# The orders of three engines inside a half of a Fourier layer, written out call by call

**Profiler page.** One profiled execution on the slowest core, in us unless ns is written; L12 is line 12 of the kernel. 1 busy time (PEld: TensorE's weight loads), 2 busy tenths in 40 slices (PEclk: granted clock), 3 DMA queues, 4 the chain that ended last, 5 costly groups with the idle time before them and its releaser, 6 DMA issues. The chain is left out here.

```text
span 1474.8 us, 45373 instructions
## 1 busy us (share of the span) xinstructions
PE 1324.1 (90%) x20004; PEld 565.9 (38%) x20004; DVE 987.7 (67%) x1257; ACT 638.2 (43%) x840; POOL 296.3 (20%) x425
## 2 busy tenths in 40 slices
PE   5879889899899898899878829999999999999998
PEld 2524334244244243343332214544444444443332
DVE  3378888887888887888768946443653537446563
ACT  0234445445354444454455515434443335444533
POOL 5536226045053062161330030000000000000000
PEclk9999999999999999999899959999999999999999
DMA  6644646546455456365543143001001010000000
GB/s 100 183 89 127 157 109 179 136 124 187 95 148 162 107 159 157 91 165 139 136 131 68 12 69 73 2 2 30 2 2 30 2 30 2 2 1 1 16 8 22
DMA packets 112372, 119.96 MB, mean 81 GB/s; under 512 B 67248, under 2 KB 96256, under 8 KB 110898
## 3 DMA queue, kind: packets, MB, share of 16 engines
q1 hardware_dynamic: 89858, 77.95, 21.7%
q0 software_dynamic: 16480, 38.44, 10.2%
q10 hardware_dynamic: 5840, 0.66, 0.5%
HBM read 75.96 MB, written 35.80 MB: 76 GB/s over the span
## 5 line engine op out<-in xcount | busy, mean ns | idle before, releaser
L468 ACT ACTIVATE r<-ps 128x2048 f32<-128x2048 f32 x128 | 240.3, 1877 | 273.4 <-PE ps L797 272.9
L592 DVE STREAM_TRANSPOSE rt<-r 128x2048 f32<-128x2048 f32 x128 | 291.4, 2278 | 2.7 <-ACT r L468 1.7
L1451 ACT ACTIVATE e<-ps_tok 128x512 f32<-128x512 f32 x336 | 170.7, 615 | 219.3 <-PE ps_tok L1521 218.5
L797 PE MATMUL ps<-field,tab 24*64 24x512 f32 x2048 | 149.6, 640 | 20.6 <-ACT r L468 15.3
L607 DVE STREAM_TRANSPOSE field<-ps 128x1024 f32<-128x1024 f32 x128 | 157.5, 1230 | 8.7 <-PE ps L786 7.7
L1539 PE MATMUL ps_tok<-e,kept 128*64 128x512 f32 x672 | 160.4, 603 | 1.6 <-ACT e L1451 1.5
L1521 PE MATMUL ps_tok<-ft 64*128 64x512 f32 x672 | 159.4, 606 | 0.7 <-ACT ft L1409 0.7
L1178 DVE STREAM_TRANSPOSE turned_e<-e 128x1024 f32<-128x1024 f32 x120 | 139.0, 1213 | 16.2 <-ACT e L1451 15.8
L387 POOL DMA_DIRECT2D wch<-in_fwt x96 | 56.9, 593 | 403.5 <-PE ps L752 390.7
L825 PE MATMUL ps<-rt,gsel 128*32 128x512 f32 x1024 | 130.4, 629 | 6.8 <-DVE qacc L601 3.2
L395 POOL TENSOR_SCALAR wch<-wch,tab 128x384 f32<-128x384 f32 x96 | 120.7, 1257 | 63.5 <-DMA wch<-in_fwt 61.8
(11 more groups left out here) (203 smaller groups left out, 1196.7 us busy)
## 6 DMA issues: line engine op xcount, KB each, us to landing
wch<-in_fwt POOLq DMA_DIRECT2D x96, 192.0 KB, 3.1
wch<-in_fwt POOLq DMA_DIRECT2D x192, 96.0 KB, 3.3
modes_scratch<-zo SPq DMA_DIRECT2D x96, 192.0 KB, 2.9
rs<-new_modes_scratch SPq DMA_DIRECT2D x72, 192.0 KB
new_modes_scratch<-rr SPq DMA_DIRECT2D x24, 432.0 KB
zt<-modes_scratch SPq DMA_DIRECT2D x16, 576.0 KB, 8.6
fi<-kept SPq DMA_DIRECT2D x80, 64.0 KB, 2.0
zt<-modes_scratch SPq DMA_DIRECT2D x16, 288.0 KB
```

Of the source, the lines that this page charges most:

```text
L468: nc.scalar.activation(r[:, n % 2, :, :], ps[:, 0:4, :], ACT.Relu).then_inc(r_ok, 1)
L592: v.transpose(rt[:, n % 3, :, :], r[:, n % 2, :, :]).then_inc(rt_ok, 1)
L797: last = mm(ps[64 * j:64 * j + 64, q, :].rearrange("p (xo n) -> p xo n", xo=8), db[rows, :], src, start=True, stop=True)
L1451: nc.scalar.activation(e[:, n % 6, 512 * h:512 * h + 512], ps[:, S_BANKS[n % 3][h], :], ACT.Exp).then_inc(exp_ok, 1)
```

**Starting point.**

| | us |
|---|---|
| time, median of 3 runs | 1483.17 |
| lowest and highest | 1476.07, 1484.5 |
| time of the profiled execution | 1476.62 |
| its span in the profile | 1474.8 |
| TensorE busy | 1324.1 (90%) |
| VectorE busy | 987.7 (67%) |
| ScalarE busy | 638.2 (43%) |
| GpSimd busy | 296.3 (20%) |

**Reference program.**

```python
def fourier_layer(x, fw_i):
    x_ft = jnp.fft.rfft2(x, s=(M, N), norm='ortho')
    w_lo = fw_i[0, ..., 0] + 1j * fw_i[0, ..., 1]
    w_hi = fw_i[1, ..., 0] + 1j * fw_i[1, ..., 1]
    lo = jnp.einsum('bixy,ioxy->boxy', x_ft[:, :, :M1, :M2], w_lo)      # M1 = M2 = 12 modes
    hi = jnp.einsum('bixy,ioxy->boxy', x_ft[:, :, -M1:, :M2], w_hi)
    out_ft = jnp.zeros(x_ft.shape, dtype=x_ft.dtype)
    out_ft = out_ft.at[:, :, :M1, :M2].set(lo)
    out_ft = out_ft.at[:, :, -M1:, :M2].set(hi)
    return jnp.fft.irfft2(out_ft, s=(M, N), norm='ortho')

for i in range(L):                                                      # L = 4
    x1 = fourier_layer(h, fw[i])
    x1 = jax.nn.relu(conv1x1(x1, w1_w[i], w1_b[i]))
    x1 = conv1x1(x1, w2_w[i], w2_b[i])
    h = h + x1
h = conv1x1(jax.nn.relu(conv1x1(h, q1_w, q1_b)), q2_w, q2_b)
```

**Patch.** The loops that built the order of a pair by conditions on its number are replaced by written-out lists for ScalarE, VectorE and TensorE: one for each of the first six halves, one for the seventh, and a short loop for the eighth. The computation, tiles and DMA lists are the same. On ScalarE the evacuations stand at new places:

```diff
+            for phase in range(PHASES - 2):
+                n, p, c = 2 * PHASE * phase, PHASE * phase, MODES * (phase + 1)
+                rectified(n)
+                if phase >= 1:
+                    modes_evac(p - 2)
+                rectified(n + 1)
+                if phase >= 1:
+                    modes_evac(p - 1)
+                rectified(n + 2)
+                rectified(n + 3)
+                rectified(n + 4)
+                modes_evac(p)
+                mixed_evac(c)
...
+                rectified(n + 13)
+                rectified(n + 14)
+                modes_evac(p + 5)
+                rectified(n + 15)
+            n, p, c = 2 * FULL, FULL, MODES * (PHASES - 1)
+            rectified(n)
+            modes_evac(p - 2)
+            rectified(n + 1)
+            modes_evac(p - 1)
...
```

On VectorE:

```diff
+            for phase in range(PHASES - 2):
+                n, p, c = 2 * PHASE * phase, PHASE * phase, MODES * (phase + 1)
+                if phase >= 1:
+                    transposed(n - 1)
+                    modes_y_evac(n - 1)
+                if phase >= 1:
+                    bias_add(c)
+                transposed(n)
+                field_evac(n + 2)
+                if phase >= 1:
+                    q_add(p - 1)
+                transposed(n + 1)
+                modes_y_evac(n)
+                field_evac(n + 3)
+                modes_y_evac(n + 1)
+                transposed(n + 2)
+                q_add(p)
+                field_evac(n + 4)
+                modes_y_evac(n + 2)
+                modes_add(c)
+                field_evac(n + 5)
+                modes_y_evac(n + 3)
+                modes_add(c + 1)
+                transposed(n + 3)
+                modes_add(c + 2)
+                transposed(n + 4)
...
+                field_evac(n + 13)
+                q_add(p + 4)
+                transposed(n + 10)
+                modes_y_evac(n + 10)
+                transposed(n + 11)
+                modes_y_evac(n + 11)
+                field_evac(n + 14)
+                transposed(n + 12)
+                q_add(p + 5)
+                field_evac(n + 15)
+                modes_y_evac(n + 12)
+                transposed(n + 13)
+                modes_y_evac(n + 13)
+                transposed(n + 14)
+                q_add(p + 6)
+                field_evac(n + 16)
+                modes_y_evac(n + 14)
+                field_evac(n + 17)
+            n, p, c = 2 * FULL, FULL, MODES * (PHASES - 1)
+            transposed(n - 1)
+            modes_y_evac(n - 1)
+            field_evac(n + 2)
+            bias_add(c)
+            transposed(n)
+            transposed(n + 1)
+            field_evac(n + 3)
+            q_add(p - 1)
+            field_evac(n + 4)
+            transposed(n + 2)
+            q_add(p)
...
```

On TensorE the waits that stood inside `inverse_x`, `new_modes` and `to_q` are set by the list, `inverse_x` of a coming round stands further ahead, and `modes_forward` of a round stands at new places:

```diff
-                if n >= 6 and n % 2 == 0 and n // 2 - 3 < FULL:
-                    pe.wait_ge(x_ev, n // 2 - 1 if fresh(n // 2 - 1) else n // 2 - 2)
...
-            def new_modes(pair, a_done):
+            def new_modes(pair):
                 pe.wait_ge(t_ev, 2 * pair + 2)
-                pe.wait_ge(a_ev, a_done)
                 if pair >= 1:
...
-                if forward(2 * pair + 1):
-                    pe.wait_ge(t_ev, 2 * pair + 2)
...
+            for phase in range(PHASES - 2):
+                n, p, c = 2 * PHASE * phase, PHASE * phase, MODES * (phase + 1)
                 inverse_y(n)
-                if forward(n - 1):
-                    if now:
-                        pe.wait_ge(sp_ok, now[0] + 1)
-                    modes_forward(n - 1)
-                if 0 <= pair - 2 < FULL and pair % PHASE != 1:
-                    new_modes(pair - 2, n + 2)
-                early = FULL < pair < FULL + PHASE
-                if early:
+                pe.wait_ge(a_ev, n + 2)
+                if phase >= 1:
+                    new_modes(p - 2)
+                inverse_y(n + 1)
+                if phase >= 1:
+                    pe.wait_ge(x_ev, p - 1)
+                inverse_x(n + 2)
+                if phase >= 1:
+                    pe.wait_ge(t_ev, n)
+                    to_q(p - 1)
+                pe.wait_ge(a_ev, n + 3)
+                if phase >= 1:
+                    new_modes(p - 1)
+                    pe.wait_ge(q_ad, p)
+                modes_forward(n)
+                inverse_y(n + 2)
+                if phase >= 1:
+                    pe.wait_ge(x_ev, p)
+                inverse_x(n + 3)
+                modes_forward(n + 1)
+                inverse_y(n + 3)
+                pe.wait_ge(t_ev, n + 2)
+                to_q(p)
+                inverse_x(n + 4)
+                pe.wait_ge(q_ad, p + 1)
+                modes_forward(n + 2)
+                inverse_y(n + 4)
+                pe.wait_ge(t_ev, n + 3)
+                add_modes(c)
+                inverse_x(n + 5)
+                pe.wait_ge(sp_ok, c + 1)
+                modes_forward(n + 3)
+                pe.wait_ge(a_ev, n + 6)
+                new_modes(p)
+                pe.wait_ge(t_ev, n + 4)
+                add_modes(c + 1)
+                pe.wait_ge(r_ok, n + 5)
+                mix(c)
+                pe.wait_ge(x_ev, p + 1)
+                inverse_x(n + 6)
+                add_modes(c + 2)
+                pe.wait_ge(zc_ev, c + 1)
+                inverse_y(n + 5)
+                pe.wait_ge(sp_ok, c + 3)
+                to_q(p + 1)
+                pe.wait_ge(r_ok, n + 6)
+                mix(c + 1)
+                out_modes(c)
+                pe.wait_ge(q_ad, p + 2)
+                modes_forward(n + 4)
+                mix(c + 2)
+                inverse_x(n + 7)
+                pe.wait_ge(t_ev, n + 5)
+                add_modes(c + 3)
+                pe.wait_ge(zc_ev, c + 3)
+                pe.wait_ge(zo_ev, c + 1)
+                inverse_y(n + 6)
...
+                inverse_y(n + 11)
+                add_modes(c + 11)
+                inverse_x(n + 13)
+                pe.wait_ge(sp_ok, c + 12)
+                to_q(p + 4)
+                pe.wait_ge(r_ok, n + 12)
+                mix(c + 10)
+                out_modes(c + 9)
+                pe.wait_ge(q_ad, p + 5)
+                modes_forward(n + 10)
+                pe.wait_ge(zc_ev, c + 11)
+                pe.wait_ge(zo_ev, c + 10)
+                inverse_y(n + 12)
+                pe.wait_ge(a_ev, n + 14)
+                new_modes(p + 4)
+                modes_forward(n + 11)
+                pe.wait_ge(r_ok, n + 13)
+                out_modes(c + 10)
+                mix(c + 11)
+                pe.wait_ge(x_ev, p + 5)
+                inverse_x(n + 14)
+                out_modes(c + 11)
+                pe.wait_ge(t_ev, n + 12)
+                to_q(p + 5)
+                pe.wait_ge(zo_ev, c + 12)
+                inverse_y(n + 13)
+                inverse_x(n + 15)
+                pe.wait_ge(q_ad, p + 6)
+                modes_forward(n + 12)
+                inverse_y(n + 14)
+                modes_forward(n + 13)
+                pe.wait_ge(a_ev, n + 16)
+                new_modes(p + 5)
+                inverse_y(n + 15)
+                pe.wait_ge(t_ev, n + 14)
+                to_q(p + 6)
+                pe.wait_ge(x_ev, p + 6)
+                inverse_x(n + 16)
+                pe.wait_ge(q_ad, p + 7)
+                modes_forward(n + 14)
+                inverse_x(n + 17)
+                modes_forward(n + 15)
+            n, p, c = 2 * FULL, FULL, MODES * (PHASES - 1)
+            inverse_y(n)
+            pe.wait_ge(a_ev, n + 2)
+            new_modes(p - 2)
+            inverse_y(n + 1)
+            pe.wait_ge(x_ev, p - 1)
+            inverse_x(n + 2)
+            pe.wait_ge(t_ev, n)
+            to_q(p - 1)
+            pe.wait_ge(a_ev, n + 3)
+            new_modes(p - 1)
+            inverse_y(n + 2)
+            pe.wait_ge(x_ev, p)
+            inverse_x(n + 3)
+            inverse_x(n + 4)
+            inverse_y(n + 3)
+            to_q(p)
+            inverse_x(n + 5)
+            inverse_y(n + 4)
+            pe.wait_ge(q_ad, p + 1)
+            add_modes(c)
+            inverse_x(n + 6)
+            add_modes(c + 1)
+            pe.wait_ge(r_ok, n + 5)
+            mix(c)
+            add_modes(c + 2)
+            pe.wait_ge(zc_ev, c + 1)
+            inverse_y(n + 5)
+            pe.wait_ge(sp_ok, c + 3)
+            to_q(p + 1)
+            pe.wait_ge(r_ok, n + 6)
+            mix(c + 1)
+            out_modes(c)
+            pe.wait_ge(q_ad, p + 2)
+            add_modes(c + 3)
+            mix(c + 2)
+            inverse_x(n + 7)
+            pe.wait_ge(zc_ev, c + 3)
+            pe.wait_ge(zo_ev, c + 1)
+            inverse_y(n + 6)
+            add_modes(c + 4)
+            inverse_x(n + 8)
+            add_modes(c + 5)
+            pe.wait_ge(r_ok, n + 7)
+            out_modes(c + 1)
+            mix(c + 3)
+            out_modes(c + 2)
+            inverse_x(n + 9)
...
+            for pair in range(FULL + PHASE, PAIRS * L):
```

(205 more changed lines are left out.)

67 lines of the change are left out of this document (66 added, 1 removed).

**Estimate beforehand.** The prediction took TensorE, the engine with least room, to bound the six halves with a forward transform. Its terms, 20 us there plus 6 in the seventh half, made 26 us (1.8%): 1458 us, range 1436 to 1482.

**After the run.**

| | before | after |
|---|---|---|
| time, median, us | 1482.12 (4 runs) | 1463.4 (4 runs, 1462.33 to 1465.24) |
| profiled execution, us | 1476.62 | 1465.24 |
| first to last rectifier of the operator, us | 763.0 | 749.2 |
| six halves with a forward transform, us | 610.9 | 597.2 |
| seventh half, us | 95.5 | 93.9 |

The account below looks back on a forecast made before the run.

Parts of the forecast that it names:

- the whole room: Six halves with a forward transform: TensorE busy 565 of 616 us, so reordering could gain at most the remaining 51 us.
- VectorE as nearly full: Edge of a half: VectorE idle only 1.3 us between output adds 11.3 us apart, so TensorE's saved waits mostly reappear there.
- Covering the 0.8 us behind the output product: An inverse product between output and forward products covers the forward product's 0.8 us wait for the output add, 13.0 us in 550.
- 20 us in six halves: Six halves with a forward transform: 3 to 4 us gained in each, out of about 8, some 20 us together.
- its sentence on the other side: Seven halves: engines wait at new places, some 3 us each; few buffers, modes back from DRAM in less time; about 1500 us.
- 6 us in the seventh half: Seventh half: TensorE busy 61.6 of 75 us, VectorE 50.7; small waits for VectorE's transpositions can be filled, gaining 6 us.
- Nothing from the eighth half: Eighth half: it keeps its order, so no gain comes from there.

**Why the prediction was right, and which of its steps failed.**

**The time.** Forecast were 1458 us and a range of 1436 to 1482; measured were 1463.4. The direction and the range were right. The gain was 18.7 us where the sum had 26.

**Main cause.** The gain stands in the six halves with a forward transform, and two parts of the new order give it together. At a full clock such a half took 101.5 us in the mean before and 96.9 in the new order with the wait for a store, told below, taken out. Of these 4.7 us, 1.9 remain when each output product again stands directly ahead of the forward product that waits 0.8 us for its addition (99.6 us a half; the kernel then took 1471.2 us, 0.9933 of before, interval 0.9893 to 0.9973). In the traces they stand mostly in the spectral pairs: VectorE's list now has a 2.3 us transposition between two mode additions where VectorE had stood idle, its waits for mode products fell from 56.6 to 34.1 us (33.5 in that run), and the 18 distances between groups of mode additions from 255.4 to 246.0 us (245.8). That the place of this transposition sets the pace there is shown: with it behind both additions, and TensorE's list left as the change has it, the kernel took 1487.2 us. That place is not the old one either (ahead of both), so the run does not say what this move alone gave. The other 2.7 us of a half come from the inverse products put between those two: with them and the store moved the kernel took 1446.3 us, without them 1471.2, of which six times 2.7, an estimated 16 us, stand at a full clock. The change as it stands took 1463.4, because the store took back 17 us.

**What bounds the kernel.** The prediction took TensorE's idle time in the six halves, 51 us, for the whole room and TensorE's waits for what the order would take away. The gain stayed within the 51 us, but that account failed: TensorE's own waits shrank only from 46.8 to 42.0 us while the six halves became 13.7 us shorter, and its busy time, taken as fixed, fell by 5.8 us. The two engines hand each other single buffers and PSUM banks, so they stop in turn. The prediction did name VectorE as nearly full, but only at the edges of a half; in the spectral pairs it had idle time too, in the wrong place.

**Covering the 0.8 us behind the output product.** The prediction counted this as the first term of the gain, and took most of it to turn up as another wait. Applied alone to the old order it did: all 14.7 us of this wait went, TensorE waited for VectorE's transpositions and ahead of the output products instead, and the kernel took 0.9974 of before (interval 0.994 to 1.0008). In the new order the cover pays its full price: with output and forward products put side by side again in the change the kernel took 1497.8 us, 34 above it. The moves do not add up; undoing this one, or setting the transposition behind both additions, each takes the whole gain or more.

**20 us in six halves.** Measured were 13.7 in the traces. The size of 3 to 4 us a half was about right at a full clock (4.7 with the store out of the way). The failed step is a term that the sum did not have: the new order has the fifth pair's new modes ready 11.2 us behind the evacuation of the fourth's, where it was 13.1 before, and the store that must empty the tile has not landed. TensorE waited 12.6 us for it, and in four of six halves came back at the lower clock level, with a mean clock of 0.54 to 0.57 in the 4 to 7 us behind the wait. With the store issued ahead of a load in the DMA queue, and nothing else changed, the kernel took 1446.3 us, 17 us less than the change as it stands, and the six halves were 25 us shorter than before instead of 13.7. The prediction had the transfers only in its sentence on the other side, and there the wrong direction, modes coming back rather than going out. The Trainium skill's page DMA: Bandwidth & Descriptors, section Rules for kernel authors, says to issue a transfer early and wait for it late. The traces agree in direction: with the issue 1.7 us sooner behind the evacuation (0.9 us instead of 2.6), 16.9 of ScalarE's 18.5 us of waiting went. The exchange also took two loads from ahead of the store, so what the earlier issue alone gave is not shown.

**6 us in the seventh half.** Measured were 1.7 in the traces, and 1.5 to 3 by putting the old order back. TensorE's idle time there did fall, from 17.4 to 13.5 us (its wait for inverse transpositions from 4.9 to 3.5, that for mode additions from 2.7 to 1.1), but its busy time grew from 78.1 to 80.4 us as the mean clock fell from 0.91 to 0.87. At nearly equal clocks the term comes out: the old order of this half took 93.8 us at 0.95 (the kernel before with the store moved), the new one 88.0 at 0.94 (the change with the store moved), one execution of each. So what the term lacked is the clock, which the prediction took as given.

**Nothing from the eighth half.** It took 58.1 us at a mean clock of 0.91 where it was 56.5 at 0.96, with the same order but for its start; its half-speed stretches differ from run to run.

**What to carry to other kernels.**

Where two engines pass single buffers to and fro, read the waits of both, and ask of each wait which long operation of the same list could stand in the gap. Covering a wait on one engine alone may only move it (14.7 us covered here gave nothing clear by itself); with the other engine's list changed too it paid. An order that runs ahead asks every tile back sooner, so the sum needs a term for each store that must land before its tile is written again: the distance from the last read to the next write, before and after, against the time from issue to landing.

**What the runs showed of the hardware.**

A TensorE wait of 1.4 to 3.2 us in the middle of a busy half was followed in four of six halves by a stretch mostly at the lower of the two clock levels. In the second of the six halves, on TensorE's timeline after the change:

```profile
252.87 1.92 PE L998 MATMUL ps<-rt,gsel 128*32 128x512 f32 x16
...
264.10 1.15 PE L962 MATMUL ps<-zt,tab 48*64 48x192 f32 x16 [2.42 <-ACT rr L443]
...
265.82 2.98 PE L998 MATMUL ps<-rt,gsel 128*32 128x512 f32 x16
```

The same 16 products of `to_q` took 1.92 us ahead of the wait and 2.98 behind it. In the first and the sixth half the wait (2.35 and 1.58 us) was followed by a clock of 1.00, so the length of the wait alone does not say whether the clock falls. Taking the 12.6 us of waits away made the six halves 11.3 us shorter, all of it in the four halves where the clock had fallen (11.4 us).

A store issued directly behind two loads of 288 KB each in the same queue landed late enough for ScalarE to wait 2.4 to 4.0 us in each half; exchanged with them, 0.7 us at most.
